# A recurrence solved by sweeps: 16-bit inputs ahead of sweep zero, exact inputs later, both refills on ACT

**Profiler page.** How to read it: one execution, slowest core, us unless ns; L and a number is a source line. 1 busy time by engine, 2 the same in 40 slices (tenths; PEclk the granted TensorE clock), 3 DMA queues, 4 the chain that set the end, 5 groups by cost and what they waited for, 6 DMA issues and landing times.

```text
span 79.5 us, 1714 instructions; the slowest of 8 cores (76.5 to 79.5 us)
## 1 busy us (share of the span) xinstructions
PE 71.5 (90%) x488; PEld 60.6 (76%) x488; DVE 62.3 (78%) x254; ACT 52.7 (66%) x203; POOL 5.8 (7%) x12
## 2 busy tenths in 40 slices
PE   6869954899999999899999999999989999999950
PEld 6757833677887676699999999999977898766820
DVE  0015889887888899999999999999996369988620
ACT  0706563977777799999999999999950288170000
POOL 1004001000000000000000000000000991000000
PEclk9999999955555999999999999999999999999999
DMA  0950850000000000000000000000000000000022
GB/s 2 239 124 16 277 219 0 0 8 8 0 0 0 0 0 0 0 8 0 4 0 0 0 0 8 0 4 0 0 0 4 0 8 0 0 0 0 0 70 74
DMA packets 1343, 2.14 MB, mean 27 GB/s; under 512 B 412, under 2 KB 1204, under 8 KB 1332
## 3 DMA queue, kind: packets, MB, share of 16 engines
q1 hardware_dynamic: 900, 1.74, 6.9%
q10 hardware_dynamic: 432, 0.27, 1.3%
HBM read 1.74 MB, written 0.26 MB: 25 GB/s over the span
## 4 chain that ended last, share of the span: by engine, by line
PE 75%; DVE 10%; DMA 5%; issue 4%; ACT 2%; DVEq 0%
PE bank L283 49%; PE bank L397 9%; PE bank L310 6%; DMA w_in_sb<-w_in 5%; PE bank L454 5%; PE bank L448 3%; DVE reset_round L634 3%; DVE update L638 2%; DVE state_round L642 2%; PE bank L441 1%; PE bank L413 1%; ACT cand L556 1%; DVE in_low L809 1%; DVE x L647 1%; DVE out_sb L752 1%
## 5 line engine op out<-in xcount | busy, mean ns | idle before, releaser
L283 PE MATMUL bank<-in_high,ident_round 128*128 128x256 f32 x56 | 20.0, 402 | 2.0 <-DVE in_low L809 1.0
L283 PE MATMUL bank<-state_full,w_rec_sb 128*128 128x128 f32 x112 | 20.2, 303 | 0.2 <-DVE state_full L642 0.2
L556 ACT ACTIVATE cand<-bank 128x128 f32<-128x128 f32 x56 | 15.6, 279 | 6.0 <-PE bank L283 5.1
L638 DVE SCALAR_TENSOR_TENSOR update<-z_gate,cand 128x128 f32<-128x128 f32 x60 | 16.7, 279 | 2.5 <-ACT cand L556 1.3
L283 PEld LDWEIGHTS bank<-state_full,w_rec_sb 128*128 128x128 f32 x112 | 15.6, 189 | 1.1 <-ACT bank L564 0.3
L553 ACT ACTIVATE z_gate<-bank 128x128 f32<-128x128 f32 x56 | 15.7, 280 | 0.6
L283 PEld LDWEIGHTS bank<-in_high,ident_round 128*128 128x128 f32 x56 | 11.8, 234 | 2.5 <-DVE in_high L807 1.2
L642 DVE TENSOR_TENSOR_SCAN state_round<-z_gate,update 128x129 f16<-128x129 f32 x28 | 11.9, 424 | 0.1
L642 DVE TENSOR_TENSOR_SCAN state_full<-z_gate,update 128x129 f32<-128x129 f32 x28 | 11.8, 421 | 0.0
L283 PE MATMUL bank<-reset_full,w_rec_sb 128*128 128x128 f32 x56 | 10.9, 276 | 0.4 <-ACT cand L556 0.4
L283 PE MATMUL bank<-state_round,w_rec_round 128*128 128x128 f16 x56 | 9.8, 254 | 0.2
(11 more groups left out here) (82 smaller groups left out, 78.3 us busy)
## 6 DMA issues: line engine op xcount, KB each, us to landing
moe_w<-w_moe SPq DMA_DIRECT2D x1, 968.0 KB
x_sb<-x_t SPq DMA_DIRECT2D x2, 128.0 KB, 3.6
out_t<-out_sb SPq DMA_DIRECT2D x2, 128.0 KB, 2.7
w_in_sb<-w_in ACTq DMA_DIRECT2D x1, 192.0 KB, 3.8
w_rec_sb<-w_rec SPq DMA_DIRECT2D x1, 192.0 KB, 4.1
small_sb<-small ACTq DMA_DIRECT2D x1, 37.5 KB, 3.9
ident_bf<-identity ACTq DMA_DIRECT2D x1, 32.0 KB, 4.3
sel_sb<-selectors SPq DMA_DIRECT2D x1, 24.0 KB
```

Source lines behind the costliest of these rows:

```text
L283: return pe.matmul(dst, lhs, rhs, start=start, stop=stop, skip_group_check=True)
L556: return act.activation(row_tokens(cand, b, count), bank_of(H, b, count), ACT.Tanh)
L638: return dve.scalar_tensor_tensor(out=update[:, b:b + count, 1:SLOT], in0=z_gate[:, b:b + count, 1:SLOT], scalar=1.0, in1=by_row(row_token ...
```

**Starting point.**

| What | Value |
|---|---|
| time, median of 3 runs | 81.44 us (81.33 to 81.82) |
| profiled execution: its time | 81.31 us |
| span of its slowest core (core 4) | 79.5 us |
| spans of the 8 cores | 76.5 to 79.5 us |
| mean granted TensorE clock by core | 0.936 (core 4) to 0.997 |
| busy: PE, DVE, ACT, POOL | 71.5, 62.3, 52.7, 5.8 us |
| chain that ended last | PE 75%, DVE 10%, DMA 5%, issue 4%, ACT 2% |

**Computes.**

```python
# GRU over T = 128 steps, for all 32 rows, C = 128
Z = sigmoid(xz + H @ Whz.T + bhz)        # xz = X @ Wxz.T + bxz, xr and xh alike
R = sigmoid(xr + H @ Whr.T + bhr)
H_tilda = tanh(xh + R * H @ Whh.T + bhh)
H = Z * H + (1.0 - Z) * H_tilda
Y = H @ Whq.T + bhq
x = x + Y
...
# mixture of experts on every token: one shared expert, 8 routed ones, top 2 by router score
x = x + (shared_out + routed_out) / 3
```

**Modification.** Ahead of sweep zero, x and the input weights are rounded to 16 bits, and PE forms the input part in the gate banks from these. A 16-bit seed is now two matmuls, the 16-bit input projection and a matmul of the two bias rows against ones, in place of one identity matmul of in_high. The float32 projections are made during the sweeps: the candidate's per chunk, its high and low part written by ACT with a subtraction on PE between them, those of r and z row by row. ACT now writes both the r and the z refills. GpSimd issues the transfers of the small operands and of the bias rows. Sweep zero's z and candidate of the first chunk are made row by row. The warming matmuls at the start are 70 in place of 50, and the 8 later ones go.

```diff
-IN_ORDER = ((Z, 0), (H, 0), (R, 0), (H, 1), (Z, 1), (R, 1))
+FIRST_ORDER = ((Z, 0), (H, 0), (Z, 1), (H, 1))
...
+KEEP_HIGH = {B + CB + b: b for b in range(B)}
+KEEP_REST = {2 * B + CB * c: c for c in range(CHUNKS)}
+KEEP_LOW = {item + B: b for item, b in KEEP_HIGH.items()}
+KEEP_EXACT = {3 * B + CB * (gate * B + b): (gate, b) for gate in (R, Z) for b in range(B)}
+WARM_UP, WARM_TURN = 70, 10
...
+        x_round = sb("x_round", [P, N], F16)
+        w_in_round = sb("w_in_round", [P, GATES * P], F16)
+        bias_rows_sb = sb("bias_rows_sb", [2, GATES * P])
+        bias_round = sb("bias_round", [2, GATES * P], F32R)
+        ones_wide = sb("ones_wide", [2, CN])
+        ones_round = sb("ones_round", [2, CN], F32R)
...
-            def seed(gate, c, full=False):
-                dst = gate_bank[gate][c]
-                add(dst, ident_round[:, :], tokens(in_high[:, gate, :], c), start=True)
-                if full:
-                    add(dst, ident_round[:, :], tokens(in_low, c))
+            def gate_cols(tensor, gate):
+                return tensor[:, gate * P:(gate + 1) * P]
+            def add_input(gate, c):
+                return add(gate_bank[gate][c], gate_cols(w_in_round, gate), tokens(x_round, c), start=True)
+            def add_bias(gate, c):
+                add(gate_bank[gate][c], gate_cols(bias_round, gate), ones_round[:, :])
+            def seed(gate, c):
+                add_input(gate, c)
+                add_bias(gate, c)
+            def seed_exact_cand(c):
+                add(gate_bank[H][c], ident_round[:, :], tokens(in_high, c), start=True)
+                add(gate_bank[H][c], ident_round[:, :], tokens(in_low, c))
...
+            keep_warm(banks[6], WARM_UP)
+            pe.wait_ge(x_rounded, 1)
+            pe.wait_ge(w_in_zh_rounded, 1)
+            add_input(Z, 0).then_inc(first_done, 1)
+            add_input(H, 0).then_inc(first_done, 1)
+            pe.wait_ge(w_in_r_rounded, 1)
+            add_input(R, 0)
+            pe.wait_ge(x_rounded, 2)
+            add_input(Z, 1).then_inc(first_done, 1)
+            add_input(H, 1).then_inc(first_done, 1)
+            add_input(R, 1)
+            def first_biases(c):
+                pe.wait_ge(z_done, (c + 1) * CB)
+                add_bias(Z, c)
+                pe.wait_ge(cand_done, (c + 1) * CB)
+                add_bias(H, c)
+            def exact_cand_input(c):
+                pe.matmul(cand_in[c][:, 0:CN], gate_cols(w_in_sb, H), tokens(x_sb, c), start=True, stop=True).then_inc(cand_in_done, 1)
+            def subtract_high(c):
+                pe.wait_ge(cand_high, (c + 1) * CB)
+                if c == 0:
+                    pe.wait_ge(ident_rounded, 2)
+                add(cand_in[c][:, 0:CN], ident_minus[:, :], tokens(in_high, c)).then_inc(cand_rest, 1)
+            def exact_gate_input(gate, b):
+                if b == 0:
+                    pe.wait_ge(cand_low, CB if gate == R else B)
+                pe.matmul(row_tokens(kept[gate], b), gate_cols(w_in_sb, gate), row_tokens(x_sb, b), start=True, stop=True).then_inc(kept_done, 1)
...
+            def seed_gate(gate, item):
                 if item + B >= FULL_ITEM:
                     return
-                if item >= B:
-                    pe.wait_ge(r_done, swept(item))
-                    pe.wait_ge(z_done, item + 1)
+                pe.wait_ge(r_done if gate == R else z_done, swept(item) if gate == R else item + 1)
+                seed(gate, chunk_of(item))
+            def seed_cand(item, full):
+                if item + B >= ITEMS or next_full(item) != full:
+                    return
+                pe.wait_ge(cand_done, item + 1)
+                if full:
+                    pe.wait_ge(cand_low, (chunk_of(item) + 1) * CB)
+                    seed_exact_cand(chunk_of(item))
                 else:
-                    c = chunk_of(item)
-                    pe.wait_ge(r_high, c + 1)
-                    pe.wait_ge(z_high, c + 1)
-                seed(R, chunk_of(item))
-                seed(Z, chunk_of(item))
-            def seed_of_cand(item):
-                if item + B >= ITEMS:
-                    return
-                if item >= B:
-                    pe.wait_ge(cand_done, item + 1)
-                else:
-                    pe.wait_ge(h_high, chunk_of(item) + 1)
-                    pe.wait_ge(h_low, chunk_of(item) + 1)
-                seed(H, chunk_of(item), next_full(item))
+                    seed(H, chunk_of(item))
...
-            pe.wait_ge(rounded, 1)
-            seeds_of_gates(CB - 1)
-            keep_warm(banks[1], WARM_FIRST)
-            pe.wait_ge(rounded, 2)
+            pe.wait_ge(bias_rounded, 1)
+            add_bias(R, 0)
+            add_bias(R, 1)
+            exact_cand_input(0)
+            first_biases(0)
             for item in range(B, ITEMS + 1):
                 if item < ITEMS:
                     gate_of_item(R, item)
+                    if closes_chunk(item - 1) and item > B:
+                        seed_gate(R, item - 1)
+                    if closes_chunk(item - 2) and item > B + 1:
+                        seed_gate(Z, item - 2)
                     gate_of_item(Z, item)
-                if item == B:
-                    pe.wait_ge(r_high, 1)
-                    project(R, 1)
-                if closes_chunk(item - 2) and item - 2 >= CB:
-                    seeds_of_gates(item - 2)
-                if closes_chunk(item - 3):
-                    seed_of_cand(item - 3)
+                if closes_chunk(item - 3) and item > B + 2:
+                    seed_cand(item - 3, True)
                 if item > B:
                     cand_of_item(item - 1)
+                if closes_chunk(item - 2) and item > B + 2:
+                    seed_cand(item - 2, False)
+                if item == B + 1:
+                    first_biases(1)
+                    exact_cand_input(1)
+                if item in KEEP_REST:
+                    subtract_high(KEEP_REST[item])
+                if item in KEEP_EXACT:
+                    exact_gate_input(*KEEP_EXACT[item])
...
-            act.dma_start(small_sb[:, :], small).then_inc(small_loaded, 16)
...
+            def first_z(c, b, count):
+                act.wait_ge(first_done, in_order(Z, c))
+                act.activation(z_gate[:, b:b + count, 1:SLOT], by_row(bank_of(Z, b, count)), ACT.Sigmoid, bias=bias_of(Z)).then_inc(z_done, count)
+            def first_cand(c, b, count):
+                act.wait_ge(first_done, in_order(H, c))
+                act.activation(row_tokens(cand, b, count), bank_of(H, b, count), ACT.Tanh, bias=bias_of(H)).then_inc(cand_done, count)
...
-            def refill_r(item):
+            def refill(gate, item):
                 if closes_chunk(item) and next_full(item):
-                    act.wait_ge(r_done, swept(item))
+                    act.wait_ge(r_done if gate == R else z_done, swept(item) if gate == R else item + 1)
+                    if item < FULL_ITEM:
+                        act.wait_ge(kept_done, (gate + 1) * B)
                     c = chunk_of(item)
-                    act.activation(gate_bank[R][c], in_ps[R][c], ACT.Identity, bias=bias_of(R)).then_inc(r_seeded, 1)
+                    act.activation(gate_bank[gate][c], in_ps[gate][c], ACT.Identity, bias=bias_of(gate)).then_inc(r_seeded if gate == R else z_seeded, 1)
+            def keep_cand(b, dst, low):
+                if low:
+                    act.wait_ge(cand_rest, b // CB + 1)
+                else:
+                    act.wait_ge(cand_in_done, b // CB + 1)
+                act.activation(row_tokens(dst, b), row_tokens(cand_in[b // CB], b % CB), ACT.Identity, bias=bias_of(H)).then_inc(cand_low if low else cand_high, 1)
+            act.wait_ge(w_in_loaded, 16)
+            round_to(w_in_round[:, Z * P:], w_in_sb[:, Z * P:]).then_inc(w_in_zh_rounded, 1)
+            act.wait_ge(bias_ready, 1)
+            for b in range(CB):
+                first_z(0, b, 1)
+                first_cand(0, b, 1)
+            first_z(1, CB, CB)
+            first_cand(1, CB, CB)
+            act.wait_ge(w_rec_loaded, 16)
+            round_to(w_rec_round[:, Z * P:H * P], w_rec_sb[:, Z * P:H * P]).then_inc(w_rec_z_rounded, 1)
...
+                    refill(R, item - 2)
                     act.wait_ge(h_pre, swept(item - 2))
                     candidates((item - 2) % B).then_inc(cand_done, 1)
+                    refill(Z, item - 2)
                 if item < ITEMS:
                     act.wait_ge(r_pre, swept(item))
                     r_gate(item % B, r_of(item)).then_inc(r_done, 1)
+                    if item in KEEP_HIGH:
+                        keep_cand(KEEP_HIGH[item], in_high, False)
+                    if item in KEEP_LOW:
+                        keep_cand(KEEP_LOW[item], in_low, True)
                     act.wait_ge(z_pre, swept(item))
                     z_gates(item % B).then_inc(z_done, 1)
-                if item == B:
-                    round_r(1)
...
```

(112 more changed lines are left out.)

**Outcome.** The edit cost 31.3% of the run time.

The kernel after takes 106.79 us (median of 4 runs, 106.17 to 107.74), against 81.38 us for the kernel before beside it: a ratio of 1.313, 95% interval 1.298 to 1.328. Forecast was 79.4 us. The spans of all eight cores lie between 101.8 and 104.4 us, with a mean granted clock of 0.750 to 0.765.

A forecast was written before the change was run, and what follows sets the result against it. It took PE to have no slack at 1.2 GHz, DVE to hide most seed work at 2.4 GHz, and ACT to bound the float32 sweeps. Terms -2.3 - 1.2 + 1.8 + 0.7 - 1.0 = -2.0 us: 81.44 to 79.4 us, range 77.2 to 82.0.

The forecast's parts named there:

- Doubled seeds: 16-bit sweeps: a two-matmul seed adds about 0.2 us at 1.2 GHz, 3.6 us for about 18 seeds, half taken: +1.8 us.
- The length of the slow stretch: 16-bit sweeps at 1.2 GHz: PE is idle less before the fall, so half of the 3.6 us was taken.
- The rival named for the other side: Low clock as long or longer, seeds cost 3.6 us, ACT slows float32 sweeps: about 83.0 us; slower by over 1%: 0.19.
- Start: Before sweep zero: 16-bit projections bring the first recurrent matmul from 9.62 to about 7.3 us, a gain of 2.3 us.
- the waits behind it: Right after the first recurrent matmul: PE's waits for rounded inputs go, a gain of another 1.2 us.
- Float32 projections among the sweeps: Float32 projections that come back among the sweeps cost perhaps 0.7 us more.
- refills on ACT: Float32 sweeps: 14 z refills leave DVE, ACT becomes the bound, only 0.07 us counted for each: -1.0 us.

**Why the prediction was wrong.**

The prediction was 79.4 us with 77.2 to 82.0 us as its range and 0.62 for faster; the kernel took 106.79 us, 31% slower. Its terms, one by one:

- **Doubled seeds: forecast +1.8 us, measured +27.1 us (the kernel after against the same with bias matmuls over 128 rows, 106.79 - 79.68). This is the step that failed, and the main cause of the outcome.** The input part of a 16-bit gate bank (the seed) became two matmuls, of which the second adds the bias over 2 partitions. The prediction priced the second matmul of a seed as one more 256-column matmul, 0.2 us at 1.2 GHz, counted 18 of them in a slow stretch of the old length, and halved that. That price holds for a matmul over all rows: with one a seed takes 0.44 us at 1.2 GHz in place of 0.29 us. The prediction passed over that the bias matmul contracts over 2 partitions. In these traces a matmul over fewer rows than its neighbours isn't overlapped with them: at 1.2 GHz its weight load starts 0.35 us after the start of the matmul ahead, and the next load 0.50 us later. I read this as the array emptying before it and behind it, with its weight load bare. The seed took 0.86 us, 0.57 us more than the old one at the same clock. With nothing changed but 126 rows of zeros added to the bias operands, the seed took 0.44 us and the kernel 79.68 us. The kernel before, with a 2-row matmul of zeros put into each 16-bit seed and nothing else, took 109.97 us; with the same matmul over 128 rows, 82.97 us.
- **The length of the slow stretch.** The prediction reasoned that PE is idle less before the fall to the 1.2 GHz level, so the stretch there would shrink. It grew from about 10 us to about 51 us. With bias matmuls over 128 rows the reasoning came true: the longest stretch was some 7 us, and three cores had none. With the bias over 64 rows seven cores fell to 1.2 GHz (median 103.7 us) and one stayed at 2.4 GHz and took 83.6 us, some 7 us more than cores at that clock with 128 rows. By this one core, of the 27 us some 7 are the emptying at the high clock, and some 20 the low clock, in which each emptying is longer and PE, now the bound of every 16-bit sweep, runs at half speed. That the emptied PE doesn't regain the clock is inferred and not shown by itself: with 128 rows it was back within some 7 us, in the 16-bit sweeps themselves; with 2 or 64 rows only after the float32 matmuls had begun (with 2 rows the last bias matmul started at 53.6 us and the clock came back at about 61 us). What in the broken-up schedule holds the clock down stays open; 64 rows did no better than 2.
- **The rival named for the other side, 83.0 us,** had the right place, the doubled seeds at the low clock, but the old length of the stretch and the price of a matmul over all rows, and the range, up to 82.0 us, left no room for more. Its terms as they are named (-3.5 us at the start, +3.6 and +0.7 us in the 16-bit sweeps, 14 times 0.1 us in the float32 ones) come to 83.6 us, not 83.0 us.
- **Start: forecast -2.3 us for the first recurrent matmul and -1.2 us for the waits behind it, measured -1.3 us (9.62 to 8.33 us) and -1.0 us, to the first candidate matmul 11.93 to 9.65 us.** The medians of the eight cores say much the same, 9.3 to 8.2 us and 11.6 to 9.2 us. The mechanism was right, the size of the first off: the bias operands, issued by GpSimd, took 4.8 us in place of 3.9 us, and ACT waited 2.08 us for their sum. The forecast had no term for that transfer.
- **Float32 projections among the sweeps, forecast +0.7 us, and refills on ACT, forecast -1.0 us.** DVE's 0.37 us was taken away and ACT became the bound, as forecast, but the gain was next to nothing: two items of the later float32 sweeps went from 1.83 to 1.78 and 1.81 us in turn, earlier pairs took up to 2.06 us with the bias over 128 rows, and from the first to the last scan of the float32 sweeps that kernel took 24.7 to 24.8 us against 24.9 us, -0.1 us. The forecast of 0.07 us for each refill was mis-sized. The projections weren't timed by themselves.
- **Together,** the change with 128-row bias matmuls measures 79.68 us beside 81.4 us, -1.7 us (ratio 0.977, 0.964 to 0.991). That the forecast sum of -2.0 us is near it is luck, as its terms missed one another's way. By the medians of the eight cores the first candidate matmul came 1.7 us earlier, where 3.5 us were forecast; from there to the first float32 matmul it took 20.2 us against 19.7 us, 0.5 us more, where 2.5 us were forecast; and the float32 sweeps gave 0.1 us of the 1.0 us. In the kernel after, with its 2-row matmuls, the same middle stretch took 45.9 us, and there the loss lies.

The Trainium skill, page "TensorEngine Tiling (Array Packing)", section "Key Properties", says that changing the tiling mode drains TensorE, and the page counts 64-row and 32-row tiles as modes of their own. The traces agree: with 64 rows a seed takes 0.29 us longer at 2.4 GHz and 0.42 us longer at 1.2 GHz than with 128.

The Trainium skill, page "TensorE: Matmul & The Clock Gate", section "What's actually happening", says that the low clock is the default and activity lifts it. Here the clock stayed at the low level from about 10 to about 61 us while the PE row of the profile stood at 9, so this row, which counts each matmul to a modelled end, doesn't tell whether the clock will rise; in the same 16-bit sweeps the weight loads were busy about half the time.

**What to carry to other kernels.**

Before a small matmul (a bias by ones, a few rows) goes among full ones, count its switch of rows, not its columns: two breaks in the overlap and a bare weight load, here 0.3 to 0.4 us each time it is sandwiched between 128-row matmuls. Padding its operands with zeros to all 128 partitions cost a memset and a copy ahead of the sweeps and won 27 us here. And where a stretch already falls to the low clock, price matmuls that break the overlap for the case that the clock doesn't come back (42 added matmuls of zeros over all rows took 1.6 us and left it at 0.979 to 1.000, over 2 rows they took 28.6 us), and look at the weight loads and at "issue" idle time rather than at PE's busy share.

**What the runs showed of the hardware that was not expected.**

- A matmul over 2 partitions and one over 64 cost the same among 128-row ones: a seed of 0.86 us at 1.2 GHz with either, 0.44 us with 128 rows.
- The granted clock behaved as a state that is kept: of eight cores with one program (the bias over 64 rows), seven ran the 16-bit sweeps at 0.5 and one at 1.0, with spans of 102.1 to 104.3 and 83.6 us, in one run.
- The type of a bare weight load matters where it otherwise wouldn't: 0.28 us for the float32 one and 0.10 us for the 16-bit one at 1.2 GHz, 7 us of the whole kernel (99.84 against 106.79 us, the former one run).
- Fourteen 2-row matmuls, one in two items, among the float32 matmuls of the last seven sweeps left the clock at 1.0 and cost 3.0 us in all.
